# An audio tower on one core: earlier release of gathered rows, expert units one ahead instead of two, and small VectorE work moved to earlier waits

**Profile.** One profiled execution on the slowest core, in us unless ns is written; L12 is line 12 of the kernel. 1 busy time (PEld: TensorE's weight loads), 2 busy tenths in 40 slices (PEclk: granted clock), 3 DMA queues, 4 the chain that ended last, 5 costly groups with the idle time before them and its releaser, 6 DMA issues.

```text
span 782.6 us, 7242 instructions
## 1 busy us (share of the span) xinstructions
PE 503.4 (64%) x2288; PEld 358.3 (46%) x2288; DVE 564.5 (72%) x1351; ACT 168.9 (22%) x226; POOL 250.3 (32%) x238
## 2 busy tenths in 40 slices
PE   1999960100988469797988986596683140489964
PEld 1667720100856447475756553252351010368854
DVE  5978859799978679889963279669767949613453
ACT  0212300100221003030302340321410101154664
POOL 1000000788777105200001785877866000000000
PEclk9999975555687579899776556566665675689986
DMA  4330031000000000000000000000001000000001
GB/s 150 84 122 1 1 142 42 1 1 0 1 2 0 0 1 2 0 2 1 1 0 16 8 6 5 6 6 5 6 5 6 0 0 0 0 1 0 0 1 39
DMA packets 21298, 13.01 MB, mean 17 GB/s; under 512 B 16024, under 2 KB 17942, under 8 KB 21008
## 3 DMA queue, kind: packets, MB, share of 16 engines
q1 hardware_dynamic: 14848, 9.47, 4.0%
q0 software_dynamic: 6144, 1.04, 2.1%
q10 hardware_dynamic: 272, 2.10, 0.7%
HBM read 11.50 MB, written 1.10 MB: 16 GB/s over the span
## 4 chain that ended last, share of the span: by engine, by line
PE 40%; DVE 30%; POOL 10%; issue 9%; ACT 4%; DVEq 3%; DMA 1%; POOLq 1%; ACTq 0%
POOL gs L592 10%; PE ps L1710 4%; PE ps L1597 4%; PE ps L1457 3%; PE ps L1540 3%; DVE room L958 2%; PE ps L1476 2%; PE ps L1652 2%; PE ps L1493 2%; PE ps L1477 2%; PE ps L1643 2%; PE ps L1571 2%; DVE eroom L1267 2%; PE ps L1587 2%; PE ps L1583 2%
## 5 line engine op out<-in xcount | busy, mean ns | idle before, releaser
L592 POOL DMA_INDIRECT gs<-src_table,sidx x96 | 130.7, 1361 | 125.2 <-DMA src_table<-tok 85.9
L573 POOL DMA_INDIRECT routed<-kint,posi x96 | 111.3, 1160 | 30.4 <-issue 30.4
L1672 PE MATMUL ps<-eroom,ident 124*124 124x480 f32 x96 | 54.8, 739 | 65.3 <-DVE eroom L1272 65.3
L1457 PE MATMUL ps<-ident,tok 124*64 124x124 f32 (+1 forms) x168 | 26.1, 332 | 106.2 <-DVE tok L1041 89.3
L1457 PEld LDWEIGHTS ps<-ident,tok 124*64 124x64 f32 (+1 forms) x168 | 25.2, 191 | 107.9 <-issue 64.8
L1672 PEld LDWEIGHTS ps<-eroom,ident 124*124 124x124 f32 x96 | 23.3, 250 | 99.2 <-DVE eroom L1272 72.3
L560 POOL TENSOR_TENSOR nop<-nop 1x1 f32<-1x1 f32 x9 | 3.3, 368 | 193.3 <-DMA routed<-zfill 117.5
L1067 DVE TENSOR_SCALAR tok<-iota_p,p_d 128x124 bf16<-128x124 bf16 x256 | 42.4, 258 | 12.6 <-issue 12.6
L1597 PEld LDWEIGHTS ps<-big 124*124 124x124 f32 (+1 forms) x288 | 44.2, 250 | 3.3 <-issue 3.3
L1597 PE MATMUL ps<-big 124*124 124x65 f32 (+1 forms) x288 | 44.8, 335 | 1.0 <-ACT big L659 1.0
L1643 PE MATMUL ps<-tok,w 64*128 (+1 forms) x48 | 41.8, 1050 | 4.6 <-ACT big L670 4.6
(11 more groups left out here) (404 smaller groups left out, 1065.7 us busy)
## 6 DMA issues: line engine op xcount, KB each, us to landing
big<-in_x_dram SPq DMA_DIRECT2D x2, 1728.0 KB, 11.1
ebuf<-in_L_ffn_edge_index_dram ACTq DMA_DIRECT2D x1, 2048.0 KB, 8.5
tok<-in_x_dram SPq DMA_DIRECT2D x1, 1728.0 KB, 7.0
routed<-kint,posi POOLq DMA_INDIRECT x96
gs<-src_table,sidx POOLq DMA_INDIRECT x96, 2.7
tok<-in_x_dram SPq DMA_DIRECT2D x1, 1440.0 KB
tok<-in_x_dram SPq DMA_DIRECT2D x6, 125.0 KB
out_dram<-h SPq DMA_DIRECT2D x4, 168.0 KB
```

The source lines that it names most:

```text
L573: nc.gpsimd.indirect_dma_start(routed, bass.IndirectOffsetOnAxis(posi[:, j:j + 1], 0), kint[:, j:j + 1], None).then_inc(sent, 16)
L592: nc.gpsimd.indirect_dma_start(gs[:, k, j, :], None, src_table, bass.IndirectOffsetOnAxis(sidx[:, k, j:j + 1], 0)).then_inc(g_in[k], 16)
L1457: return mm(out_, in_, ident[0:n, 0:n], start=True, stop=True)
L1672: ins = mm(ps[0:P, 6 + k, 0:AU], ident[0:P, 0:P], vr[:, s, :], start=(s == 0), stop=(s == SC // 2 - 1))
```

**Timings so far.**

- time before: 791.19 us (789.42 to 791.69, 3 runs)
- profiled execution: 784.36 us, span 782.6 us, mean granted clock 0.734
- busy share of the span: PE 64%, VectorE (DVE) 72%, ScalarE (ACT) 22%, GpSimd (POOL) 32%
- chain that ended last: PE 40%, DVE 30%, POOL 10%, issue 9%, ACT 4%
- gathers, L592: 96 DMA starts, 130.7 us busy, 1361 ns each
- halving add, L1272: 6 instructions, 24.9 us busy, 4158 ns each

**Task.**

```python
h = tok(x)                                   # softmax over a window of 9 tokens, weighted sum
h = h + attention(layernorm(h))              # full softmax attention per sequence
h = h + moe_gat(layernorm(h), edge_index)    # below
h = h + sigmoid_attention(layernorm(h))
h = h + lns_linear(layernorm(h))             # exp/log linear layer

def moe_gat(x, edge_index):                  # 262144 edges (src, dst), plus self loops
    hg = (x @ W_gat).reshape(M, 4, 4)        # 4 heads x 4 experts
    e = leaky_relu(a_src[src] + a_dst[dst])
    alpha = segment_softmax(e, dst)
    agg = segment_sum(hg[src] * alpha, dst) + b_gat
    scores = layernorm(agg).mean over heads
    w = softmax(top_2(scores))               # gate of 2 of the 4 experts
    return sum_e gate_e * (gelu(x @ W1[e] + b1[e]) @ W2[e] + b2[e])
```

**Change tried.** VectorE signals `g_used` with the last multiplication that reads `gs`, and decodes the next rows behind the exponents' argument; before, both came after the halving add, a drain and a memset. The halving add is four instructions of two slices each. On GpSimd the drain moves from ahead of the 16 gathers to behind them. One expert unit, not two, runs ahead of the loop; units 1 to 4 stand in the first four chunks, and unit 5 stands on TensorE and ScalarE right behind unit 4, ahead of the fifth chunk's sums and exponentials. On VectorE the token softmax, the shift of `wl`, the sum for `digit_of` and the copies for `b2r` move to earlier places: ahead of the wait for `cnt_row`, ahead of the wait for `share_ps`, and behind it.

```diff
@@ -65,7 +65,7 @@
     assert M < KS
     RC = 8
     BA, BR = 80, 16
-    assert (2 + 2 * PAIRS) * 4 == G
+    assert (1 + 2 * PAIRS + 1) * 4 == G
     TW = H + HE
     U = G
     SC = 16
@@ -602,8 +602,9 @@
                 for k in range(2):
                     pool.wait_ge(decoded, 2 * i + (k + 1))
                     pool.wait_ge(g_used, 2 * i + k)
-                    go()
+                    nc.gpsimd.tensor_tensor(nop[:, :], nop[:, :], nop[:, :], ALU.add)
                     fetch_sources(k)
+                    pool.drain()
 
         @block.scalar
         def _(act):
@@ -673,8 +674,7 @@
             act.wait_ge(self_arg, 1)
             nc.scalar.activation(wself[:, :, :], wself[:, :, :], ACT.Exp)
             nc.scalar.activation(wcl[:, :, :], wcl[:, :, :], ACT.Exp).then_inc(self_exp, 1)
-            for n in range(2):
-                experts(0, n)
+            experts(0, 0)
 
             def weights(i, k):
 
@@ -689,7 +689,8 @@
             with act.Fori(0, PAIRS) as i:
                 for k in range(2):
                     weights(i, k)
-                    experts(2 * i, k + 2)
+                    experts(2 * i, k + 1)
+            experts(0, 2 * PAIRS + 1)
             with act.Fori(PAIRS, n_chunks2) as i:
                 for k in range(2):
                     weights(i, k)
@@ -851,6 +852,18 @@
                 dve.drain()
             V.memset(mark[:, 0:1], 0.0).then_inc(cnt_ready, 1)
 
+            dve.wait_ge(c_ready, 4)
+            dve.wait_ge(w_in, 16 * N_W)
+            V.tensor_tensor(digit_of[:, :], ident[:, 0:U], ident[:, DP:DP + U], ALU.add)
+            dve.drain()
+            for j in range(2, 4):
+                V.tensor_tensor(digit_of[:, :], digit_of[:, :], ident[:, DP * j:DP * j + U], ALU.add)
+                dve.drain()
+            V.tensor_copy(b2r[:, :], b2_rows[:, :])
+            dve.drain()
+            V.tensor_tensor(b2r[32:33, :], b2_rows[32:33, :], b2r[32:33, :].bitcast(F32), ALU.subtract)
+            V.memset(nmx[:, :, :], 0.0)
+            V.tensor_copy(ones33[:, :], ones[0:33, 0:P])
             dve.wait_ge(cnt_row, 1)
             V.tensor_reduce(nf[:, 0:3], ps[0:1, 3, 0:384].rearrange("p (n c) -> p n c", n=3), AX.X, ALU.max)
             dve.drain()
@@ -861,9 +874,6 @@
             dve.drain()
             V.tensor_scalar(ni[:, 0:3], nf[:, 0:3], 1.0, None, ALU.max).then_inc(rounds_ready, 2)
             dve.wait_ge(rounds_ready, 2)
-            dve.wait_ge(c_ready, 4)
-
-            dve.wait_ge(w_in, 16 * N_W)
             V.scalar_tensor_tensor(wl[:, 1, :], wl[:, 0, :], -1.0, wl[:, 0, :], ALU.mult, ALU.max)
             dve.drain()
             V.tensor_scalar(wl[:, 1, :], wl[:, 1, :], 1e-8, None, ALU.add).then_inc(wl_dve, 1)
@@ -930,12 +940,33 @@
                 owners_of(1, i, bass.ds(RA + BR * i, BR), BR)
             dve.drain()
 
+            dve.wait_ge(wl_act, 1)
+            V.tensor_reduce(mw[:, :], wl[:, 1, :], AX.X, ALU.max)
+            dve.drain()
+            V.tensor_scalar(wl[:, 1, :], wl[:, 1, :], mw[:, 0:1], None, ALU.subtract).then_inc(wl_dve, 1)
+            dve.wait_ge(sc_ps, 2 * WIN)
+            for pr in range(PAIRS):
+                for bb in range(2):
+                    b = 2 * pr + bb
+                    V.tensor_copy(wts[:, T * b:T * b + T, :],
+                                  ps[0:P, 2 * pr, 0:2 * T * WIN].rearrange("p (b t s) -> p b t s", b=2, s=WIN)[:, bb])
+            dve.drain()
+            V.tensor_reduce(wsm[:, :], wts[:, :, :], AX.X, ALU.max)
+            dve.drain()
+            V.tensor_tensor(wts[:, :, :], wts[:, :, :], wsm[:, :].to_broadcast([P, G, WIN]), ALU.subtract).then_inc(sc_shift, 1)
             dve.wait_ge(share_ps, 1)
             for n in range(2):
                 V.tensor_reduce((share0, share)[n][:, :], ps[:, 5 + n, 0:4 * P].rearrange("p (s o) -> p o s", s=4), AX.X, ALU.add)
             dve.drain()
             V.tensor_tensor(share[:, :], share[:, :], share0[:, :], ALU.add).then_inc(shares_ready, 1)
 
+            dve.wait_ge(sc_exp, 1)
+            V.tensor_reduce(wsm[:, :], wts[:, :, :], AX.X, ALU.add)
+            dve.drain()
+            V.reciprocal(wsm[:, :], wsm[:, :])
+            dve.drain()
+            V.tensor_tensor(wts[:, :, :], wts[:, :, :], wsm[:, :].to_broadcast([P, G, WIN]), ALU.mult)
+            dve.drain()
             dve.wait_ge(tot_ps, 1)
             V.tensor_reduce(nf[:, 2:3], ps[0:1, 3, 384:384 + P], AX.X, ALU.max)
             V.tensor_copy(base[:, 0, :], ps[:, 3, 0:P])
@@ -974,10 +1005,6 @@
                 places_of(1, bass.ds(RA + BR * i, BR), BR)
             dve.drain()
 
-            dve.wait_ge(wl_act, 1)
-            V.tensor_reduce(mw[:, :], wl[:, 1, :], AX.X, ALU.max)
-            dve.drain()
-            V.tensor_scalar(wl[:, 1, :], wl[:, 1, :], mw[:, 0:1], None, ALU.subtract).then_inc(wl_dve, 1)
             dve.wait_ge(wT_ps, 1)
             V.tensor_copy(wT[:, :, :], ps[0:C, 1, 0:3 * C].rearrange("p (k c) -> p k c", k=3))
             for n, w in enumerate((wq_st, wk_st)):
@@ -985,27 +1012,8 @@
                               ps[0:C, 1, C * n:C * n + C].unsqueeze(1).to_broadcast([C, 2, C]))
             V.tensor_copy(wlT[:, :], ps[:, 1, 3 * C:3 * C + 128])
             V.tensor_copy(mw_row[:, :], ps[0:P, 1, 320:320 + C])
-            V.memset(nmx[:, :, :], 0.0)
-            V.tensor_copy(ones33[:, :], ones[0:33, 0:P])
             V.tensor_copy(wsT2[:, :].rearrange("p (a c) -> p a c", a=2),
                           ps[0:C, 1, 384:384 + C].unsqueeze(1).to_broadcast([C, 2, C])).then_inc(w_prep, 1)
-            dve.wait_ge(sc_ps, 2 * WIN)
-            for pr in range(PAIRS):
-                for bb in range(2):
-                    b = 2 * pr + bb
-                    V.tensor_copy(wts[:, T * b:T * b + T, :],
-                                  ps[0:P, 2 * pr, 0:2 * T * WIN].rearrange("p (b t s) -> p b t s", b=2, s=WIN)[:, bb])
-            dve.drain()
-            V.tensor_reduce(wsm[:, :], wts[:, :, :], AX.X, ALU.max)
-            dve.drain()
-            V.tensor_tensor(wts[:, :, :], wts[:, :, :], wsm[:, :].to_broadcast([P, G, WIN]), ALU.subtract).then_inc(sc_shift, 1)
-            dve.wait_ge(sc_exp, 1)
-            V.tensor_reduce(wsm[:, :], wts[:, :, :], AX.X, ALU.add)
-            dve.drain()
-            V.reciprocal(wsm[:, :], wsm[:, :])
-            dve.drain()
-            V.tensor_tensor(wts[:, :, :], wts[:, :, :], wsm[:, :].to_broadcast([P, G, WIN]), ALU.mult)
-            dve.drain()
             for b in range(B):
                 w, hb = xw[b], slice(T * b, T * b + T)
                 dve.wait_ge(xw_in[b], 16 if b < B - 1 else 48)
@@ -1081,14 +1089,6 @@
                                 lp[:, :].to_broadcast([128, BR, P]), ALU.is_equal).then_inc(left_oh, 1)
                 dve.drain()
 
-            V.tensor_tensor(digit_of[:, :], ident[:, 0:U], ident[:, DP:DP + U], ALU.add)
-            dve.drain()
-            for j in range(2, 4):
-                V.tensor_tensor(digit_of[:, :], digit_of[:, :], ident[:, DP * j:DP * j + U], ALU.add)
-                dve.drain()
-            V.tensor_copy(b2r[:, :], b2_rows[:, :])
-            dve.drain()
-            V.tensor_tensor(b2r[32:33, :], b2_rows[32:33, :], b2r[32:33, :].bitcast(F32), ALU.subtract)
             normed(0)
             V.memset(va[:, :, C:C + 1], 1.0)
             plane_digits()
@@ -1254,6 +1254,8 @@
                 dve.drain()
                 V.tensor_tensor(carg[:, k], mtop[:, 1 - k], mtop[:, k], ALU.subtract)
                 V.tensor_tensor(D1, D0, mtop[:, k].unsqueeze(1).to_broadcast([P, SC, H, U]), ALU.subtract).then_inc(e_arg, 1)
+                if nxt is not None:
+                    decode(k, nxt)
 
                 dve.wait_ge(sum_ps, c1)
                 add_sums(1 - k)
@@ -1264,16 +1266,16 @@
                                 corr[:, k].unsqueeze(2).to_broadcast([P, H, E, U]), ALU.mult)
 
                 for q in range(H):
-                    V.tensor_tensor(vr[:, :, HU + q * E * U:HU + (q + 1) * E * U].rearrange("p s (e u) -> p s e u", e=E),
+                    ins = V.tensor_tensor(vr[:, :, HU + q * E * U:HU + (q + 1) * E * U].rearrange("p s (e u) -> p s e u", e=E),
                                     vr[:, :, q * U:q * U + U].unsqueeze(2).to_broadcast([P, SC, E, U]),
                                     gs[0:P, k, :, H + E * q:H + E * q + E].to_broadcast([P, SC, E, U]), ALU.mult)
-                dve.drain()
-
-                V.tensor_tensor(vr[:, 0:SC // 2, :], vr[:, 0:SC // 2, :], vr[:, SC // 2:SC, :], ALU.add).then_inc(num_ready, 1)
-                dve.drain()
-                V.memset(mark[:, 0:1], 0.0).then_inc(g_used, 1)
-                if nxt is not None:
-                    decode(k, nxt)
+                ins.then_inc(g_used, 1)
+                dve.drain()
+
+                for s in range(0, SC // 2, 2):
+                    ins = V.tensor_tensor(vr[:, s:s + 2, :], vr[:, s:s + 2, :], vr[:, SC // 2 + s:SC // 2 + s + 2, :], ALU.add)
```

(13 more changed lines are left out.)

**Estimate beforehand.** VectorE was taken to bound the time ahead of the attention, and TensorE's sums, expert unit and ScalarE's copies before exponentials the edge loop. 791 - 8 + 10 gave 793 to 794 us; predicted 793.5 us, range 785 to 801.

**After the run.** Run time went up by 1.9%.

The changed kernel took 806.06 us (median of 4 runs, 802.25 to 810.47), against 791.39 us before on the same chip: ratio 1.0193, 95% interval 1.0131 to 1.0254. A run more than 1.5% above the fastest of its kernel counts as slow; every ratio goes by the other, fast runs alone, while a median covers all runs.

A forecast was written before the change was run, and what follows sets the result against it.

The forecast's parts named there:

- The edge loop, forecast at about 10 us longer: Edge loop: first chunk's exponentials 2.7 us earlier, unit 5 adds some 16 us, last chunk's wait saves 3.2 us; about +10 us.
- unit 5 was put at 16 us: Edge loop: unit 5 stands whole between unit 4 and the fifth chunk's exponentials, adding some 16 us.
- the first chunk was to gain 2.7 us: Edge loop: first chunk's exponentials no longer stand behind unit 1's copies, about 2.7 us less.
- the last chunk's wait of 3.16 us for gathered rows: Edge loop, last chunk: its 3.16 us wait for rows was to go.
- The way to a faster kernel that the forecast had named: Unit 5 at TensorE's higher clock takes some 10 us, loop loses only 4 us: 787 us; faster by over 0.3%: 0.28.
- the 8 us to be saved ahead of the attention: VectorE ahead of the attention: moved work fills waits for TensorE, saving 6.7 us plus 1.6 us; most expected to last.
- idle time beside the scatter: VectorE's later idle time put down to issue, which may take back some of the 8 us; no size given.
- an earlier release would only shorten a wait with slack: Edge loop: faster gathers and earlier release shorten VectorE's wait for gathered rows, which has slack; no separate size given.
- the tighter path: Edge loop: chunk's sums on TensorE, expert unit, its ScalarE copies, then next exponentials; VectorE waits 5.20 us in the first chunk.

**Why the prediction was wrong on the size, and right on the edge loop.**

**The main cause of the slower kernel is expert unit 5.** One unit runs ahead of the loop instead of two, four go into the first four chunks, and the last one stands whole behind unit 4 on TensorE and ScalarE, ahead of the fifth chunk's exponentials. It took 18.1 us from unit 4's last copy to its own, and VectorE's wait for these exponentials grew from 4.69 us to 23.11 us. With the units put back as they were and all else of the change kept, the wait was 5.07 us and the ratio to the kernel before 0.9978 (0.9928 to 1.0029) instead of 1.0193 (1.0131 to 1.0254). With the units alone moved the ratio was 1.0144 (1.0077 to 1.0211).

**The edge loop, forecast at about 10 us longer, was right.** From the first chunk's logits to the last adding of sums it went from 189.0 to 199.2 us in the two traces. The parts were roughly those of the forecast: unit 5 was put at 16 us and took 18.1 us; the first chunk was to gain 2.7 us and its wait fell by 4.4 us (5.20 to 0.76 us); the last chunk's wait of 3.16 us for gathered rows went. That the unit would run at TensorE's lower clock was part of this, and the granted clock was 0.50 all through it. The way to a faster kernel that the forecast had named, unit 5 at the higher clock in some 10 us, did not come about. The nearness of the sum hides a gain and a loss that the forecast had not: the earlier release saved some 5 us of loop, and moving the units cost 14.5 us beside it.

**The step that failed is the 8 us to be saved ahead of the attention, of which most was to last.** The saving was there: the attention began 10.9 us earlier. But with only this work moved the kernel was at 1.0051 (1.0010 to 1.0092), some 4 us slower and not 8 us faster, and these 12 us are as much as the distance from the forecast of 793.5 us to the 806 us measured. That they fill it so exactly is luck, since what the release gave back and what no part explains (both below) cancel. The forecast had seen idle time beside the scatter that might "take some back" and had given it nothing in the sum. It took back all. From the first sequence's weighted values to the maxima of the third, the stretch beside the scatter's end, the attention took 79.2 and 79.1 us in the two traces with VectorE's small work in its old places, and 86.5 to 89.2 us in the four with it moved. Without the scatter it took 67.1 us with the old order and 67.3 us with the moved work. So in these traces the moved work loses 7 to 10 us in this stretch, as much as it had saved, and only beside the scatter. The idle time shows on several engines: in the kernel before, between 240 and 300 us, TensorE stood for 17.0 us and VectorE for 12.3 us in waits put down to issue, and without the scatter for none and for 0.4 us. Why the stretch is longer with the moved work is open; the scatter itself was moved by only 2 us (its first DMA was issued at 139.01 us before and at 137.12 us after the change).

With 9.2 us of useless work put in where the time had been saved, the kernel took no longer than without that work (1.0022, 0.9985 to 1.0059, against 1.0051). So none of the saving reached the end. But the traces don't show an end that is fixed by the scatter: the stretch beside it was as long with the useless work (89.2 us) as without (88.0 us), and the 9 us were made good ahead of it, where the first sequence took 31.0 us at a granted clock of 0.83 instead of 39.5 us at 0.59. Both lengths come with the same code (31.2 us in the kernel before, 39.5 us in the one with the units alone moved), so this part belongs to the execution and not to the change.

**The changed kernel's own trace lost still more, and this is shown in part.** Behind the third sequence's maxima its attention took 106.9 us, the other five kernels with the scatter 91.2 to 95.5 us. The idle time can sit on other instructions. Before, 10.4 us of it were on VectorE's one-hot rows. In the changed kernel it also fell on ScalarE's exponentials. ScalarE's waits between 270 and 345 us, before and after the change ("remote" is a releaser that the trace can't place on one of this core's engines):

```profile
ACT mrow L655 <- PE ps L1618: 65.4, 2, 42.2
ACT big L659 <- PE ps L1587: 11.4, 9, 3.9
ACT big L659 <- issue: 3.9, 1, 3.9
```

```profile
ACT mrow L656 <- remote: 37.2, 1, 37.2
ACT mrow L656 <- PE ps L1620: 24.5, 1, 24.5
ACT big L660 <- remote: 21.2, 2, 11.7
ACT big L660 <- PE ps L1589: 7.3, 3, 4.5
```

While ScalarE stood for 11.7 us, TensorE stood for 4.2 and 3.5 us, and the matmuls behind that ran mostly at the lower level (granted clock 0.53 from 300 to 320 us, against 0.95 before): the weighted values of the second sequence took 15.1 us instead of 8.0 us, and those of the third too; those of the fourth took 15.0 us instead of 13.6 us. The Trainium skill, "TensorE: Matmul & The Clock Gate", Part 1, says that the clock is held down by default and that activity releases it; that fits these rows as far as the lower level follows an idle stretch. But TensorE was busy for all of the 20 us from 300 to 320 us, and unit 5 ran at 0.50 from 589 to 607 us with TensorE busy for 16.42 of 18 us, and there the measurement decides: it stayed at the lower level.

This is one way to lose time there, and not what the moved work does each time: with the units put back, and the same code up to the loop, the weighted values took 44.0 us in all, as before the change (44.8 us) and not 60.4 us. Whether they are slow in every execution of the changed kernel is open. With the moved work alone they took 44.4 us.

What in the scatter holds the engines up was not shown. The Trainium skill, "Runtime: NRT & Kernel Launch", Instruction fetch mechanics, says that each engine's instructions come in blocks through a DMA queue; a fetch that stands behind the scatter's many small writes would look like this, but no run here shows which queue waited. The traces have a hint of it. Between 260 and 291 us of the kernel before the only packets are two of the queues that the profile calls "instruction", begun at 278 and 282 us; TensorE goes on at 280.96 us. In the changed kernel one of them, begun at 265 us, took 44% of the 16 DMA engines' time in that microsecond, which is 7.0 us of one engine; with the moved work and no scatter the one begun at 261 us took 5.5%, or 0.9 us.

**That an earlier release would only shorten a wait with slack was wrong too, though it changed little.** The forecast took ScalarE's exponentials as the tighter path, by the waits of one trace (4.3 to 5.3 us for them in the first five chunks, 0.6 to 3.2 us for rows in the last four). The two paths are closer than that: in the kernel with only VectorE's moved work the later chunks waited 16.8 us in all for gathered rows and only 17.0 us in all six chunks for exponentials. Adding the release, the split add and the moved drain, which no run separates, took the loop from 190.1 to 184.7 us, and the ratio from 1.0051 to 0.9978. In the changed kernel this gain is covered: moving the units cost 9.5 us of loop without the release, and 14.5 us with it.

Worked out from the ratios, the three parts alone give +1.4% (units), +0.5% (moved work) and -0.7% (release, with the split add and the drain), 1.2% together, against 1.9% measured. The difference lies within the intervals; of the profiled run's +26 us, 6 us lie behind the loop (151.4 instead of 145.4 us), where no code was changed and where the other kernels took 145 to 146 us. TensorE's 544 matmuls there were busy for 88.0 us at a granted clock of 0.74, instead of 81.5 us at 0.79; why was not tried.

**What to carry to other kernels.**

Work that is laced into a loop to fill an engine's idle time should be counted chunk by chunk: moving one unit from ahead of the loop to behind its fourth chunk took its 18 us out of the shadow of the first gathers and put it on the path. A saving is worth only what lies behind it: where a long transfer runs beside the next stage, check first, by adding as much useless work as the change would save, whether the time moves at all. That test tells that a saving is lost, and not where: for this, cut the stage into stretches and read each in several traces, since two traces of the same code differed here by 8 us in one stretch, by TensorE's clock. Two paths through a loop whose waits differ by 2 or 3 us are both the path.

**What the runs showed of the hardware.**

- GpSimd's gathers took longer beside VectorE's two-input instructions. In the timeline of the kernel before, one gather was 3.93 us long beside the halving add of 4.16 us, against 0.94 us beside nothing:

```profile
492.96 0.94 POOL L592 DMA_INDIRECT gs<-src_table,sidx  x1 [0.30 <-issue]
...
502.43 4.16 DVE L1272 TENSOR_TENSOR eroom<-eroom 124x3840 f32<-124x3840 f32 x1
503.47 3.93 POOL L592 DMA_INDIRECT gs<-src_table,sidx  x1 [0.30 <-issue]
```

In the changed kernel, with the add in four pieces, the mean gather fell from 1361 to 1262 ns, and the add itself rose from 24.9 us to 26.2 us in all. The Trainium skill, "SBUF — State Buffer", section "SBUF: two separate sides", says that VectorE, with two SBUF inputs, and GpSimd share a port pair as an exclusive lock, held for a whole instruction; the trace agrees, as the long gather ended 0.8 us behind the add.

- In the kernel before, GpSimd issued the first 80 of the scatter's 96 indirect DMAs from 139.01 to 257.83 us, and waited for them until 290.40 us, though the trace has no packet of theirs after 260 us. In that time TensorE stood for 17.0 us and VectorE for 10.4 us in one group of instructions, in waits for which the profile shows no releaser.
- TensorE's clock stayed at 0.50 for an 18 us stretch in which it was busy for 16.42 us, and was at 0.87 on average in the 14 us before, with 13.27 us busy.
